# Moving row statistics, a low part, a key rotation and the gathers to other slots of a decoder layer's self-attention

## What was changed

All engines compute the same values from the same operands; the order of some of their instructions changes.

- The identity matrix is loaded third, behind row 0 of the input and the first weights.
- GpSimd starts one gather of a rotary table in slot 6 of each row, for the next row, where it started seven in row 0; VectorE waits for it before the key rotation of that row, where it waited for all seven at the end of row 0.
- In row 0 the second key half is rotated at the end of slot 1 where it was in slot 2, and GpSimd's first key sum goes from slot 1 to slot 0.
- The statistics of input rows 3 to 7 go from row 0 to slots 0 to 3 of row 1, and their square root from slot 3 of row 1 to slot 4; the statistics of row 2 and the first rows' square root go some operations back in the head.
- The turned row's low part (`low_xnT`) goes from slot 7, behind its scores, to the end of slot 6. The statistics of a summed row go from slot 2 to slot 6, behind that low part, in rows 1 to 6; in row 7 they stay in slot 2.

```diff
--- before.py
+++ after.py
@@ -286,7 +286,6 @@
         @block.sync
         def _(sp):
             sp.sem_inc(kv_stored, STORE_ONE)
-            sp.dma_start(ident[:], c_ident).then_inc(ident_in, 16)
             sp.dma_start(X[:, 0, :], x[0]).then_inc(x_in[0], 16)
             def load_weights(k):
 
@@ -299,7 +298,9 @@
 
                 sp.dma_start(X[:, b, :], x[b]).then_inc(x_in[b], 16)
 
-            for k in range(SELF_W):
+            load_weights(0)
+            sp.dma_start(ident[:], c_ident).then_inc(ident_in, 16)
+            for k in range(1, SELF_W):
                 load_weights(k)
             sp.dma_start(cx[:], ctx[0]).then_inc(context_in, 16)
             load_row(1)
@@ -504,7 +505,7 @@
 
             def self_slot(r, u):
                 n = r * NU + u
-                for i, at in enumerate((1, 2) if r == 0 else (1, 3) if r == NB - 1 else (3, 4)):
+                for i, at in enumerate((0, 2) if r == 0 else (1, 3) if r == NB - 1 else (3, 4)):
                     if u == at:
                         cross_key_sum(r, i)
                 if n + 2 < SLOTS:
@@ -527,8 +528,8 @@
             for r in range(NB - 1):
                 for u in range(NU):
                     self_slot(r, u)
-                    if r == 0 and u:
-                        gather(u, gathered)
+                    if u == 6:
+                        gather(r + 1, gathered)
             def split_low(g, i, u):
 
                 piece = ring[:, u % RING, :]
@@ -725,11 +726,11 @@
             spread_of(0, 1, 1)
             take_xnT(0)
             split_high1(range(0, 4))
-            spread_of(1, 3, 3)
-            load_table(ACT.Exp)
             take_v(0)
             take_kT(0)
             take_qT(0)
+            spread_of(1, 3, 3)
+            load_table(ACT.Exp)
             act.wait_ge(vz_zero, 1)
             place_v(0)
             take_xnT(1)
@@ -744,7 +745,7 @@
                     self_slot(r, u)
                     if r == 0 and u < 2:
                         split_high1(range(9 + u, 10 + u))
-                    if r == 1 and u == 3:
+                    if r == 1 and u == 4:
                         load_table(ACT.Sqrt)
                         spread_of(3, NB, NB)
                         load_table(ACT.Exp)
@@ -977,6 +978,8 @@
             def rotate_kx(r, i):
                 dve.wait_ge(kx_ps, ONE + 2 * r + i + 1)
                 dve.wait_ge(kxr_ready, ONE + 2 * r + i)
+                if r:
+                    dve.wait_ge(gathered, 16 * r)
                 tab = row(rope_x, r)
                 rotate(kxa[:], kxb[:], bank[5 + i][:], 4, XD, tab[:, 0:128], tab[:, 192:256], tab[:, 128:192])\
                     .then_inc(kxab_done, 1)
@@ -1012,22 +1015,24 @@
                         low_qT(r + 1)
                     if u == (3 if r else 0):
                         rotate_kx(r, 0)
-                    if u == (4 if r else 2):
+                    if u == 4 and r:
                         rotate_kx(r, 1)
                 else:
                     if u == 1:
                         rotate_kx(r, 0)
                     if u == 3:
                         rotate_kx(r, 1)
-                if u == 7 and r + 2 < NB:
-                    low_xnT(r + 2)
                 if n + 2 < SLOTS:
                     invert_sums(u % 2, n + 2)
                 if u == 1 and r:
                     add_attention(r - 1)
-                if u == 2 and r:
+                if u == 6 and r + 2 < NB:
+                    low_xnT(r + 2)
+                if u == (6 if r + 1 < NB else 2) and r:
                     summed_statistics(r - 1)
                 if u == 5 and r + 2 < NB:
+                    if r == 1:
+                        invert_spread(2, 3, NB)
                     norm_row(r + 2)
                 if u == 7 and r + 1 < NB:
                     low_cxT(r + 1)
@@ -1053,10 +1058,11 @@
             nc.vector.tensor_scalar(posu[:], posn[:], 0.0, float(MAXPOS - 1), ALU.max, ALU.min).then_inc(pos_ready, 1)
             low_xnT(0)
             split_low1(range(0, 3))
-            first_statistics(range(1, 3))
+            first_statistics(range(1, 2))
             dve.wait_ge(small_in, 32)
             rotate_q(0)
             rotate_k(0)
+            first_statistics(range(2, 3))
             low_kT(0)
             low_qT(0)
             invert_spread(1, 1, 3)
@@ -1075,14 +1081,12 @@
             for r in range(NB - 1):
                 for u in range(NU):
                     self_slot(r, u)
+                    if r == 0 and u == 1:
+                        rotate_kx(0, 1)
                     if r == 0 and u < 3:
                         split_low1(range(8 + u, 9 + u))
-                    if r == 0 and u in (1, 2, 3, 5, 6):
-                        first_statistics((3, 4, 5, 5, 6, 7)[u - 1:u])
-                    if r == 0 and u == 7:
-                        dve.wait_ge(gathered, 16 * (NB - 1))
-                    if r == 1 and u == 4:
-                        invert_spread(2, 3, NB)
+                    if r == 1 and u in (0, 1, 2, 3):
+                        first_statistics(((3,), (4,), (5,), (6, 7))[u])
             def norm2(b):
                 if b >= 2:
                     dve.wait_ge(xn2T_ps, b - 1)
```

## The computation

```python
x = x + self_attention(layernorm(x))             # 32 heads of 16, 8 key heads, rotary, causal
x = x + cross_attention(layernorm(x), ctx, pos)  # 32 heads of 128, 8 key heads; rotary tables gathered by pos
x = x + routed_ffn(layernorm(x))                 # 64 router outputs, top 8, bias mix
```

## The kernel as it stood

| what | value |
|---|---|
| time, median of 3 runs | 823.8 us |
| the profiled execution's own time | 823.5 us |
| its span | 821.7 us |
| PE (TensorE) busy | 766.1 us, 93% |
| DVE (VectorE) busy | 555.5 us, 68% |
| ACT (ScalarE) busy | 432.7 us, 53% |
| POOL (GpSimd) busy | 379.8 us, 46% |
| PE busy from 30.0 to 63.9 us, at a granted clock of 0.90 | 22.34 us of 33.9 |
| PE busy from 128.5 to 160.8 us, at a granted clock of 1.00 | 29.72 us of 32.3 |

### Profiler output for the unedited kernel

How to read it: one execution, slowest core, us unless ns; L and a number is a source line. 1 busy time by engine, 2 the same in 40 slices (tenths; PEclk the granted TensorE clock), 3 DMA queues, 4 the chain that set the end, 5 groups by cost and what they waited for, 6 DMA issues and landing times.

```text
span 821.7 us, 14854 instructions
## 1 busy us (share of the span) xinstructions
PE 766.1 (93%) x4440; PEld 627.5 (76%) x4440; DVE 555.5 (68%) x1995; ACT 432.7 (53%) x1456; POOL 379.8 (46%) x431
## 2 busy tenths in 40 slices
PE   7778899899898888999999999999999999999887
PEld 6656776777777666788888888888888888888773
DVE  5776555564664567777677776777676777777787
ACT  4765866766767753444453444344444443544642
POOL 5574443444434425555455544554454455454200
PEclk9989999999999999999999999999999999999998
DMA  7983422323313131311212202112112112100002
GB/s 270 230 203 104 135 72 74 114 76 102 107 57 115 43 103 61 103 39 47 70 39 74 55 27 90 39 38 79 39 39 88 29 39 91 36 4 15 1 1 103
DMA packets 64702, 62.75 MB, mean 76 GB/s; under 512 B 4688, under 2 KB 50912, under 8 KB 64624
## 3 DMA queue, kind: packets, MB, share of 16 engines
q1 hardware_dynamic: 64144, 60.67, 24.4%
q0 software_dynamic: 480, 1.14, 0.5%
HBM read 46.06 MB, written 15.73 MB: 75 GB/s over the span
## 4 chain that ended last, share of the span: by engine, by line
PE 74%; DVE 11%; ACT 8%; issue 4%; POOL 2%; DMA 1%; ACTq 0%; DVEq 0%; SPq 0%
PE bank L1311 10%; PE bank L1313 9%; PE bank L1312 9%; PE bank L1640 7%; PE bank L1644 7%; PE bank L1641 7%; PE bank L1580 7%; ACT exps L620 5%; PE bank L1319 4%; PE bank L1425 3%; PE bank L1299 2%; PE bank L1673 2%; PE bank L1671 2%; DVE neg_scores L917 2%; PE bank L1670 2%
## 5 line engine op out<-in xcount | busy, mean ns | idle before, releaser
L487 POOL TENSOR_TENSOR probs<-exps,rsums 128x256 f32<-128x256 f32 x256 | 163.9, 654 | 161.5 <-DVE rsums L925 157.3
L620 ACT ACTIVATE exps<-neg_scores,neg_max 128x128 f32<-128x128 f32 x512 | 199.5, 394 | 32.7 <-DVE neg_max L917 31.7
L838 ACT CAST pT_h<-bank 128x512 fp32r<-128x512 f32 x64 | 37.4, 584 | 136.9 <-PE bank L1319 136.9
L1311 PE MATMUL bank<-xn2T_l,wq_h 128*128 128x512 f32 x256 | 105.3, 412 | 1.5 <-DVE X L995 0.8
L1640 PE MATMUL bank<-wo_l,oT_h 128*128 128x512 f32 x256 | 100.4, 392 | 0.3 <-issue 0.3
L1313 PE MATMUL bank<-xn2T_h,wq_l 128*128 128x512 f32 x256 | 100.1, 391 | 0.0
L1312 PE MATMUL bank<-xn2T_h,wq_h 128*128 128x512 f32 x256 | 99.8, 390 | 0.0
L1641 PE MATMUL bank<-wo_h,oT_h 128*128 128x512 f32 x256 | 99.7, 389 | 0.0
L842 ACT CAST oT_h<-bank 128x512 fp32r<-128x512 f32 x64 | 37.6, 587 | 114.6 <-PE bank L1673 114.6
L620 ACT ACTIVATION_READ_ACCUMULATOR exps<-neg_scores,neg_max 128x1 f32 x512 | 97.6, 191 | 0.0
L553 POOL TENSOR_TENSOR Q<-ra,rb 128x512 f32<-128x512 f32 x64 | 83.9, 1310 | 17.9 <-DVE rb L1126 17.9
(11 more groups left out here) (171 smaller groups left out, 1675.2 us busy)
## 6 DMA issues: line engine op xcount, KB each, us to landing
ring<-in_L_xattn_Wq SPq DMA_DIRECT2D x32, 256.0 KB, 2.8
ring<-in_L_xattn_Wo SPq DMA_DIRECT2D x32, 256.0 KB, 2.6
q_stack<-q_split SPq DMA_DIRECT2D x48, 128.0 KB, 2.6
k_cross<-kxT SPq DMA_DIRECT2D x8, 512.0 KB, 3.2
v_cross<-vx SPq DMA_DIRECT2D x8, 512.0 KB, 2.9
k_g<-k_cross SPq DMA_DIRECT2D x8, 512.0 KB, 3.9
v_in<-v_cross SPq DMA_DIRECT2D x8, 512.0 KB, 5.4
X<-in_x SPq DMA_DIRECT2D x8, 256.0 KB, 6.7
```

Source lines behind the costliest of these rows:

```text
L487: nc.gpsimd.tensor_tensor(probs[:, i, h], exps[:, i, h], rsums[:, i, h].unsqueeze(2).to_broadcast([P, UH // 2, P]), ALU.mult)\
L620: last = nc.scalar.activation(exps[:, i, h, :], neg_scores[:, i, h, :], ACT.Exp, bias=neg_max[:, i, h:h + 1], scale=-1.0, accum_out=sums[: ...
L1311: nc.tensor.matmul(ps, a_h, b_l, start=(first and t == 0), stop=False)
```

## Forecast, written ahead of the run

TensorE was taken to limit the first part, so its gaps were counted: 4 (row 0) + 0.7 (gathers) + 6.4 (low part) + 4.6 (statistics) - 1.5 (losses) = 14.2 us, giving 809.5 us, range 805 to 816.

## On the chip

The kernel now needs 1.1% less time.

The changed kernel takes 814.11 us (median of 4 runs, 813.29 to 814.83); the kernel before took 822.93 us in the same comparison (4 runs). The ratio is 0.9886, with a 95% interval from 0.9869 to 0.9903: 8.8 us faster, inside the stated range of 805 to 816 us, with less gain than the 14.2 us forecast. The profiled execution took 813.7 us, its span is 811.8 us.

The account below looks back on a forecast made before the run.

Parts of the forecast that it names:

- The main cause: Low part in slot 6 instead of behind slot 7's scores closes TensorE's 1.28 us gap in rows 1 to 5: 6.4 us.
- its high part is ready in time: Steady rows: the turned row's high part was taken to be ready in time for the low part in slot 6.
- The statistics in slot 6: Moved from ahead of slot 3's scores and the key rotation, they close the 0.93 us gap in rows 2 to 6: 4.6 us.
- Rows 2 to 5: Stretch from row 2's mark through row 5, forecast 8.8 us shorter with both steady-row gaps closed.
- the step that failed: Row 1's mark to row 2's, forecast 0.8 us shorter, with table loads at unchanged cost and 0.5 us lost to crowding.
- The table loads cost the same one slot later: Row 1: moving the square root's table loads one slot later was to cost nothing extra.
- the crowding: Row 1: five input rows' statistics moved there crowd the row, a loss of 0.5 us.
- The head: Start of kernel: the first matmul waits for the later identity, about 0.5 us lost net of the earlier first rotation.
- Row 0 and the gathers: Row 0: earlier key rotation and moved statistics gain 4 us; gathers only 0.7 us, as TensorE waits 0.80 us behind them.
- The strongest counter-case: Slot 7's scores, delayed by the statistics, set the next row's start: six rows lose 2 us each, 828 us; slower 0.03.

## Looking back

### Why the prediction was right in direction and too large in size

The forecast was 809.5 us from a sum of 14.2 us (823.8 less 14.2 is 809.6); 8.8 us came. In the traces the length of a row is taken between two of its marks, slot 2's products with the values in one row and in the next; row 0 is counted from row 1's projection in the head, at 21.90 us before and 24.03 us after, to row 1's mark.

**The main cause, forecast rightly.** The turned row's low part was moved from behind slot 7's scores to the end of slot 6, and TensorE then finds it ready, or nearly so, when it wants to project the next row. With that move alone the kernel before went from 824.2 to 816.4 us (ratio 0.9908, interval 0.9886 to 0.9931). TensorE's 1.28 us wait for it in rows 1 to 5 disappeared, but for 0.28 us in row 4, and in the trace these five rows became 5.6 us shorter; 6.4 us were forecast. A further 1.6 us came in row 6, where TensorE's granted clock was 1.00 against 0.94 before. That is not the move's: a kernel that only spreads the gathers has the same 1.00 and is 1.5 us shorter there. With the statistics moved as well it took 815.1 us (0.9898), next to 814.1 us for the whole change. That its high part is ready in time was nearly so: in the changed kernel VectorE waits 0.30 us for it in each row, and TensorE 0.29 us for the low part in four of the six.

**The statistics in slot 6: right mechanism, size too large.** They stood ahead of the scores that lead to the key rotation, and moving them away was to be worth 0.93 us in each of rows 2 to 6. The gap closed in every one of them. Alone the move brought no shorter time (825.2 us against 824.2, ratio 1.0024). The statistics then stand ahead of the low part and lengthen that wait from 1.28 to between 1.68 and 1.87 us, so that rows 1 to 5 became only 1.7 us shorter in the trace. That execution took 819.0 us at a mean clock of 0.994; the nine others took 823.6 us or more at 0.986 or less, and what lowered their clock stays open. Together with the low part in slot 6 the statistics added 0.95 us in row 1 and 1.05 us in row 2 but only 0.14 to 0.56 us in rows 3 to 5 (the kernel with both moves against the one with the low part alone).

**Rows 2 to 5: 8.8 us forecast, 7.0 measured.** The prediction took both gaps as gone for good. A new wait took part of the place: in rows 3 to 5 TensorE waits 0.63, 0.39 and 0.23 us for the transfer of the stacked queries, which was early enough before, and 0.29 us for the low part. Row 2, which had neither, gained 2.18 us; rows 3 to 5 gained 1.38, 1.63 and 1.78. In row 6, with 0.4 us forecast and 0.3 measured, the 0.96 us wait for the key sum is gone, and the one for the turned context's low part, now with the statistics ahead of it, grew from 1.46 to 2.17 us.

**Row 1: the step that failed.** "The table loads cost the same one slot later" is wrong, and so is 0.5 us for the crowding. ScalarE's square root with its two table loads runs from 84.4 to 87.6 us, now in slot 4. The square root is there at 86.1 us, but the exponentials come behind the second load; VectorE stands 2.97 us for them, and it normalises row 3 only behind the sums that need them. TensorE waits 2.08 us for that normalised row, and the matmuls behind the wait run at a granted clock of 0.83 on average (88 to 98 us), spaced 0.43 us where they are 0.23 us apart at 2.4 GHz. Row 1 became 1.9 us longer instead of 0.8 us shorter: TensorE was idle 0.5 us more in it and busy 1.3 us more, at a clock of 0.95 against 1.00. The lower clock does not come with the wait every time: with the identity loaded first again the wait is 2.08 us too, the clock is 1.00 and row 1 takes 33.37 us in place of 34.42. With the loads put back in slot 3 the wait was 0.28 us, the clock 1.00 and the row 32.12 us, though the median time did not fall (814.5 us against 814.1). That is still 1.7 us more than the 30.40 us of row 1 in the kernel that moves only the low part and the summed statistics; 1.38 us of it is TensorE's wait for the key sum, which that kernel does not have. On VectorE the statistics of two input rows (1.27 us) stand ahead of the scores and the rotation that lead to it, so the crowding is its likely cause; no run shows it apart. In the changed kernel this wait is 0.75 us, 0.95 us before: in row 1 the input rows' statistics took the place of those moved away.

**The head: 0.5 us forecast, 2.1 measured.** The prediction saw that the first matmul waits for the identity, and mis-sized the delay. Behind 256 KB of input and 512 KB of weights the 64 KB land 4.58 us after their issue, where first in the queue they took 1.96 us; the first matmul moved from 3.10 to 6.37 us. The Trainium skill, "DMA: Bandwidth & Descriptors", section "Two DMAs through the same engine are not ordered", says that within one queue of one DMA engine descriptors start in order; these two durations fit that. With the identity first again row 1's projection came 2.55 us earlier, but only 1.06 us of that was left one row on, as TensorE then waited 1.94 us for the queries' transfer in place of 0.38; the times of the two kernels (813.0 and 814.1 us) do not differ clearly.

**Row 0 and the gathers.** The prediction did not count the 5.64 us for which VectorE waited for the gathers, since TensorE had work meanwhile. That holds: with one gather in each row and nothing else changed the kernel took 824.3 us against 824.2 us (ratio 1.0002), and VectorE waited 3.49 us for TensorE in the same place. The gathers count for more once the low part is early: with only the low part and the summed statistics moved, TensorE waits 1.50 us for the residual sum behind them, and in the changed kernel 0.20 us. Row 0 as a whole, with its statistics and key rotation moved and the low part early, gained 5.8 us in the trace, 1.1 us more than forecast. TensorE's idle time in it fell by 4.8 us, close to the 4.7 us forecast; its busy time fell by 0.95 us, at a clock of 0.97 against 0.94, which the forecast did not have. The parts of row 0 were not run apart from each other.

**The sum.** Against the forecast the head lost 1.6 us more, row 1 2.7 us more, rows 2 to 5 gained 1.8 us less and row 0 1.1 us more: about 5 us, the difference between the 14.2 us forecast and the 9.0 us by which row 7's mark came earlier in the traces. The late head and the longer row 1 cancel most of what row 0 gained, which is why the low part and the statistics in slot 6 alone reach the same place at row 7 (260.26 us, and 260.52 us with the whole change). The total stayed inside the range although four parts missed by 1.1 to 2.7 us. Row 0's surplus was luck: it is about the 0.95 us of busy time that came with the clock. The strongest counter-case, that slot 7's scores behind the statistics would set the next row's start, did not occur: the trace shows no wait of TensorE for probabilities from row 1 to row 6.

### What to carry to other kernels

When one engine prepares operands for the engine that sets the time, order its program by when each result is wanted, not by the stage it belongs to; a short operation behind the wrong neighbour cost 1.28 us in each of five rows. Before moving work to an earlier or later slot, write down what else stands behind it there: the statistics in slot 6 brought no shorter time until the low part stood ahead of them, and the normalisation came late because softmax sums stood ahead of it. A long wait on an engine that is not the limit, 5.64 us here, is worth what the limiting engine waits behind it (0.80 us here), and a new bound soon follows when gaps of a microsecond are closed.

### What the hardware showed that was not expected

In row 0 of the changed kernel GpSimd's sums of the keys take 2.30 us (from 39.39) and 2.18 us (from 44.27), where the same sums take 1.26 to 1.29 us in the kernel before and in row 1. Each begins within 0.2 us behind a VectorE split of weights that reads two operands from SBUF and takes 1.20 us (from 39.36 and 44.11). In the kernel before the order is once the other way round: the sum starts first and takes 1.26 us, and the split that starts 0.09 us behind it takes 2.25 us. GpSimd's lines after, then GpSimd's and VectorE's before:

```profile
39.39 2.30 POOL L504 TENSOR_TENSOR kxr<-kxa,kxb 128x512 f32<-128x512 f32 x1 [1.58 <-DVE kxb L936]
...
44.27 2.18 POOL L504 TENSOR_TENSOR kxr<-kxa,kxb 128x512 f32<-128x512 f32 x1 [0.30 <-DVE kxb L936]
```

```profile
45.50 1.26 POOL L503 TENSOR_TENSOR kxr<-kxa,kxb 128x512 f32<-128x512 f32 x1 [1.50 <-DVE kxb L935]
...
45.59 2.25 DVE L940 TENSOR_TENSOR wv_l<-X,wv_h 128x1024 fp32r<-128x1024 f32 x1
```

GpSimd's next probabilities start right behind the first of the long sums, at 41.65 us, and TensorE waits 2.46 us for them in row 0 of the changed kernel. The Trainium skill, "SBUF — State Buffer", section "SBUF: two separate sides", says that a VectorE operation with two SBUF inputs and a GpSimd operation that reads SBUF share a port pair, which the one that starts first holds for its whole instruction while the other is blocked. The trace agrees: the one behind takes 2.18 to 2.30 us, close to the 1.20 us of the split and the 1.27 us of the sum one after the other.

Executions of one kernel differ by their mean granted clock. The kernel with the statistics alone in slot 6 took from 819.0 us (0.994) to 829.6 us (0.976), a spread wider than the gain of the whole change. Even unchanged code differs: row 6 took 30.84 us in the kernel before, at a granted clock of 0.94, and 29.29 us at 1.00 in the kernel that only spreads the gathers. A single trace of such a kernel can show a gain that the median does not have.
